# A transformer layer with routed experts: an early activation table, single weight waits, and a new order for the last attention group

## The chip, the cores and the metric

The kernel runs on one core of a Trainium2 chip. The core has TensorE (PE, products and transposes), VectorE (DVE), ScalarE (ACT), GpSimd (POOL) and SyncE (SP, which here only issues DMAs and waits); the engines run side by side and meet at semaphores. The metric is the time of one execution on the device, in microseconds.

## What is computed

An input of 4 sequences of 1,024 tokens with 256 numbers each goes through attention with 16 heads and then through one of eight expert networks for each token. All numbers are float32.

```python
# attention, on layernorm(x)
q, k, v = (proj(q_w), proj(k_w), proj(v_w))            # 16 heads of 16
scores = einsum('bhid,bhjd->bhij', q, k) / 4 + alibi   # causal
out = einsum('bhij,bhjd->bhid', softmax(scores), v)
x = x + out @ o_w
# experts, on y = layernorm(x)
eid = argmax(y @ centroids.T)
alpha = sigmoid(sum(y * centroids[eid]))
xln = layernorm(y) * ln_g[eid] + ln_b[eid]
ffn = relu(xln @ w1[eid] + b1[eid]) @ w2[eid] + b2[eid]
x = x + y + alpha * ffn
```

## The kernel before, in words

Tokens are taken in 8 chunks (`CH`) of 512, each 4 tiles (`TC`) of 128. Heads are taken in 16 groups (`NG`): 4 sequences by 4 groups of 4 heads. Each engine has its own program, and its instructions run in the order in which they are written there; the semaphores alone tie the programs together. All order that matters below was written out by hand.

**The chunks.** For each chunk, x is loaded by SP, VectorE takes means and variances (`row_sums`), GpSimd the inverse deviation (`inv_std`), VectorE normalises, TensorE transposes (`turn`), ScalarE copies the transposed tokens from PSUM (`copy_xt`), and TensorE multiplies them with the q and k weights (L1961, four pieces) and the v weights (`project_v`, L1948). ScalarE, VectorE and GpSimd cut each q and k piece in three bf16 parts; VectorE's share is `residual_part` (L1272), and in its program `normalise` of the next chunk stands ahead of the residuals of this one. Chunk 0 is special: its tokens are transposed tile by tile, VectorE copies one half of them from PSUM (L1317) and ScalarE the other (`copy_xt(1, 0)`, L946), and TensorE waits for both, and for all three weight matrices on one semaphore, before its first product. SP issues 20 transfers in one row before the third chunk's x.

**The groups.** For each group n, a loop of 12 steps (`NS`) goes over the pairs of query half and key tile. A step computes scores (`exp_scores`), ScalarE takes their exponential (L1024), GpSimd zeroes what is not causal on the diagonal (`select_causal`, L826, steps 0 to 3 and 8 to 11), and two steps later TensorE multiplies with the values (`values`, L1724). The scores of group n + 1 are computed in between, for their maxima. When half a group is complete, ScalarE copies its result (`copy_o`), TensorE transposes it (`turn_output`), ScalarE copies that (`copy_turned`), VectorE takes reciprocals of the sums (`sum_reciprocals`) and GpSimd multiplies (`attention_out`, L818). When a chunk has all its heads, TensorE transposes the result again (`turn_attention`, copied by `copy_at`, L975), multiplies it with the output weights (`project`, L1755), and VectorE adds x (`residual`, L1333). Norm, choice of expert (`pick`, L1356 and after it), place of each token in its expert's list (`rank`, L1790, copied by `copy_rank`, and `fill_list`, L1808) and storing the packed token rows to DRAM (`store_packed`) follow. Six of the eight chunks are worked through all this inside the groups; the last two, chunks 6 and 7, follow the last group (n = 15).

**PSUM banks.** Small results share three banks in turn. `ring_jobs` lists all jobs in TensorE's order; each job waits until the job three places ahead of it has been read. The order in TensorE's program and this list must agree.

**The first expert tiles.** The first three tiles of 128 tokens (`FIRST`) come from the lists of the chunks that are already complete, and run while chunks 6 and 7 are still being placed. GpSimd gathers their token rows (`gather_first`, L835), TensorE transposes them (`turn_first`), ScalarE scales them (`scale_first`, L1118), and the steps `up_first` (L2010), `copy_first` (L1125), `turn_inner_first`, `rectify_first` (L1131) and `down_first` (L2027) follow, written in between the last chunks' work. The expert's number is read from a table at run time by each engine that needs it. VectorE's `pick(7)` may only start when the store of packed chunk 5 has landed, as it writes into the same buffer; ScalarE issues that store, behind both `copy_at(7)`. After the rank product of chunk 7, ScalarE's program goes on with `copy_rank(7)`, the sums of chunk 6, their store, `pack_norm(7)` (L1082), `copy_first(1, 0)`, the sums of chunk 7 and their store, on whose landing all later gathers wait.

**The other tiles.** 36 tiles (`LATE`) follow in a loop: `up` (L2091), `down` (L2101), the gather of a later tile and the store of this one.

SP loads the weights of the eight experts, 2 MB each, during and after the last groups; the loads for experts 5 and 6 wait until the last `values` is done, that for expert 7 until the last `turn_output` is.

Of the kernel before, what the change touches and what calls it, by code (L numbers as in the profile page):

```python
# [21 lines left out]
P = 128  # L22
# [76 lines left out]
def ring_jobs():  # L99

    yield "maxima", 0, 0
    for n in range(NG):
        one, two, three, four = (chunk_in(n, stage) for stage in range(4))
        is_last = n == NG - 1
        for s in range(NS):
            if not is_last:
                for h in range(HG):
                    yield "chunk", n + 1, (s, h)
            if s == 0:
                yield "maxima", n, 1  # L110
            if s == 1 and two is not None:
                yield "proj", two, 1
            if s == OUT_TURN[1] and n > 0:
                yield "out", n - 1, 1
            if s == 5 and four is not None:
                yield "list", four, 0
            if s == 5 and three is not None:
                yield "rank", three, 0
            if s == 6 and not is_last:
                yield "maxima", n + 1, 0  # L120
            if s in (7, 9) and one is not None:
                yield "at", one, s // 8
            if s == OUT_TURN[0]:
                yield "out", n, 0
            if s in (8, 9) and two is not None:
                yield "yt", two, s - 8
            if s == 10 and two is not None:
                yield "affT", two, 0
            if s == 10 and is_last:
                yield "at", CH - 2, 0  # L130
            if s == 11:
                if one is not None:
                    yield "proj", one, 0
                if two is not None:
                    yield "aff", two, 0
                if is_last:
                    yield "at", CH - 2, 1
            if is_last and s in FIRST_JOBS:
                yield FIRST_JOBS[s], 0, 0
    yield "proj", CH - 2, 0  # L140
    yield "proj", CH - 2, 1
    yield "rank", CH - 3, 0
    yield "out", NG - 1, 1
    yield "at", CH - 1, 0
    yield "at", CH - 1, 1
    yield "proj", CH - 1, 0
    yield "proj", CH - 1, 1
    yield "yt", CH - 2, 0
    yield "yt", CH - 2, 1
    yield "affT", CH - 2, 0  # L150
    yield "aff", CH - 2, 0
    yield "yt", CH - 1, 0
    yield "yt", CH - 1, 1
    yield "affT", CH - 1, 0
    yield "aff", CH - 1, 0
    yield "rank", CH - 2, 0
    yield "list", CH - 3, 0
    yield "rank", CH - 1, 0
    yield "count", CH, 0
    yield "list", CH - 2, 0  # L160
    yield "ends", CH, 0
    yield "table", CH, 0
    yield "list", CH - 1, 0
    yield "ids", CH, 0
# [39 lines left out]
def layer_kernel(nc, x, wq, wk, wv, wo, cent, ln_g, ln_b, w1, b1, w2, b2,  # L204
# [6 lines left out]
    def sem(name):  # L211
        return ctx.enter_context(nc.semaphore(name))

    with ctx:
# [131 lines left out]
        ps = ctx.enter_context(nc.psum_tensor("ps", [P, 8, HALF], F32))  # L346


        weights_in = sem("weights_in")
        ident_in, tabs_in = sem("ident_in"), sem("tabs_in")  # L350
        CONSTS = 13
        const_in = sem("const_in")
# [106 lines left out]
        def after(eng, s, value):  # L459

            if not (isinstance(value, int) and value <= 0):
                eng.wait_ge(s, value)
# [114 lines left out]
        def _(sp):  # L577
# [6 lines left out]
            sp.dma_start(x_in[:, 0, 2:TC], head[:, 2:TC]).then_inc(x_got[0], 16)  # L584
            sp.dma_start(identF[:, :], ident).then_inc(ident_in, 16)
            for i, w in enumerate((wq, wk, wv)):
                sp.dma_start(wqkv[:, i], w.rearrange("(c p) n -> p c n", p=P)).then_inc(weights_in, 16)
            load_x(0, 1)
            for at, t in ((0, b1), (E * FC, ln_g), (E * (FC + DC), ln_b), (E * (FC + 2 * DC), cent)):
                rows = t.rearrange("e (c p) -> (e c) p", p=P)  # L590
# [119 lines left out]
        def _(pool):  # L710
# [129 lines left out]
            def group(n, u):  # L840
# [3 lines left out]
                for s in range(NS):  # L844
# [15 lines left out]
                    if two is not None:  # L860
# [9 lines left out]
                            pack(pool, two, (0, 1))  # L870
                        if s >= 8 and not is_last:
                            pack(pool, two, (s - 6,))
                    if is_last and s in (9, 10):
                        gather_first(s - 9)
                    if three is not None:
                        if s == 6:
                            find_places(pool, 0, link, three)
# [62 lines left out]
        def _(act):  # L940
# [94 lines left out]
            def chunk(k, b, f):  # L1035
# [33 lines left out]
                    copy_xt(k + 2, 1 - f)  # L1069
                copy_v(1)  # L1070

            copy_xt(1, 0)
            chunks_of(chunk)
            groups_of(group)
# [60 lines left out]
            copy_aff(CH - 3)  # L1135
            copy_at(CH - 2, 1)
            copy_o(NG - 1, 1)
            copy_rank(CH - 3)
            copy_turned(NG - 1, 1)
            act.wait_ge(first_table_s, 1)  # L1140
            scale_first(0)
            copy_at(CH - 1, 0)
# [63 lines left out]
        def _(dve):  # L1206
# [276 lines left out]
            for i in range(5):  # L1483
                pick(CH - 3, i)
            residual(CH - 2, 0)
            residual(CH - 2, 1)
            sum_reciprocals(NG - 1, 1)
            row_stats(CH - 2)
            row_means(CH - 2)
            make_y(dve, CH - 2)  # L1490
# [111 lines left out]
        def _(pe):  # L1602
# [25 lines left out]
                    if t == TC - 1:  # L1628
                        last.then_inc(xt_ready, 1)
            pe.wait_ge(xt_half_sb, 1)  # L1630
            pe.wait_ge(weights_in, 16 * 3)

            in_order = ring_jobs()

# [288 lines left out]
            def chunk(k, b, f):  # L1923
# [13 lines left out]
                    score_chunk(0, 0, (first + at) // HG, (first + at) % HG)  # L1937

                def project_v(w):
                    after(pe, v_sb, 2 * k + w - 1)  # L1940
                    if k == CH - 1 and w == 0:
                        pe.wait_ge(tab_sb, 1)
                    if k == CH - 2 and w == 1:
                        pe.wait_ge(mt_sb, 1)
                    for t in range(2):
                        for c in range(DC):
                            at = (2 * w + t) * P
                            mm = pe.matmul(ps[:, 6 + w, t * D:(t + 1) * D], xnT[:, f, c, at:at + P],  # L1948
                                           wqkv[:, 2, c, :], start=(c == 0), stop=(c == DC - 1))
                        if t == 1:  # L1950
                            mm.then_inc(v_ready, 1)
                        early_scores(8 + 2 * w + t)

                pe.wait_ge(xt_sb, 2 * k + 2)
                for i in range(4):
                    m = (i % 2) * P
                    after(pe, resid_s, 4 * k + i - 3)
                    if k > EARLY and i < 2:
                        pe.wait_ge(max_s, first - 1 + i)
                    for c in range(DC):  # L1960
                        mm = pe.matmul(ps[:, 2 + i, :], wqkv[:, i // 2, c, m:m + P],  # L1961
                                       xnT[:, f, c], start=(c == 0), stop=(c == DC - 1))
                        if c == DC - 1:
                            mm.then_inc(qk_ready, 1)
                        early_scores(2 * i + c)
                    if k == CH - 2 and i == 1:
                        pe.wait_ge(v_sb, 2 * k)
                        turn_maxima(0, 0)
                    if k == CH - 1 and i == 0:
                        pe.wait_ge(tabs_in, 16 * 4)  # L1970
                        pe.wait_ge(v_sb, 2 * k - 1)
                        transpose(ps[:, 6, 0:TABS], tabs[0:TABS, :], TABS).then_inc(tab_ready, 1)
# [9 lines left out]
            pe.wait_ge(resid_s, 4 * CH)  # L1982
            groups_of(group)
            values(NG - 1, 0, NS - 2)
            project(CH - 2, 0)
            values(NG - 1, 0, NS - 1)
            project(CH - 2, 1)
            rank(CH - 3)
            pe.wait_ge(first_table_s, 1)
# [48 lines left out]
                mm.then_inc(et_ready, 1)  # L2038

            turn_first(0)  # L2040
            turn_output(NG - 1, 1)
            turn_attention(CH - 1, 0)
            turn_attention(CH - 1, 1)
            project(CH - 1, 0)
# [13 lines left out]
            turn_affinity(CH - 1)  # L2058
            rank(CH - 2)
            fill_list(CH - 3)  # L2060
            rank(CH - 1)
            count_rows()
            down_first(0, 0)
            down_first(0, 1)
            up_first(1, 0)
            fill_list(CH - 2)
# [109 lines left out]
```

## Time and profile before

| | |
|---|---|
| median of 3 runs | 947.86 us (946.99 to 948.75) |
| the profiled execution | 950.27 us, span 948.5 us |
| mean granted TensorE clock | 0.995 |
| PE busy | 908.2 us (96%) |
| DVE busy | 637.9 us (67%) |
| ACT busy | 532.4 us (56%) |
| POOL busy | 447.3 us (47%) |

The span reaches from the first to the last instruction; the time of the execution has a little more around it. Busy time of PE is that of pipelined products and says less than the waits ahead of them. The chunks take the first 113 us, the groups the time to about 629, the last chunks and first expert tiles that to about 683, and the loop of tiles the rest. A granted clock of 1.00 is 2.4 GHz, 0.50 is 1.2 GHz.

### The profile page before, as it was taken

How to read it: one execution, taken by the hardware profiler on the slowest of the kernel's cores; microseconds unless marked ns; L12 is line 12 of the kernel's file. 1: busy time of each engine (PE TensorE's matmuls, PEld its weight loads, DVE VectorE, ACT ScalarE, POOL GpSimd, SP SyncE). 2: the span in 40 equal slices, each digit the busy share in tenths (PEclk: the TensorE clock that was granted, in tenths of full speed). 3: DMA queues.
4: the chain of work that ended last, by engine and by line, in shares of the span. 5: the costliest groups of instructions: out<-in, count | busy, mean ns of one | idle time of the engine just before them, and what ended most of it. 6: DMA issues, size and time to landing. Idle time of an engine off the chain costs nothing.

```text
span 948.5 us, 19173 instructions
## 1 busy us (share of the span) xinstructions
PE 908.2 (96%) x6079; PEld 544.1 (57%) x6080; DVE 637.9 (67%) x2066; ACT 532.4 (56%) x912; POOL 447.3 (47%) x757
## 2 busy tenths in 40 slices
PE   8999999999999999999999999988999999999998
PEld 4655533333343444433433443455699999999997
DVE  4578788889888888888788888437544344434443
ACT  3554567667666666667567567645543444344342
POOL 4544422332257576667676685756322232232221
PEclk9999999999999999999999999999999999999999
DMA  7887556533652663455446423799211111111100
GB/s 241 193 244 145 150 67 70 69 38 37 87 70 41 97 69 60 78 69 78 80 50 97 82 29 73 252 337 284 91 48 51 40 53 52 49 41 51 45 23 4
DMA packets 68031, 88.57 MB, mean 93 GB/s; under 512 B 9916, under 2 KB 52271, under 8 KB 67763
## 3 DMA queue, kind: packets, MB, share of 16 engines
q1 hardware_dynamic: 60852, 71.36, 38.9%
q0 software_dynamic: 4992, 12.61, 4.5%
q10 hardware_dynamic: 2112, 3.68, 1.4%
q8 instruction: 38, 0.62, 0.3%
q14 instruction: 37, 0.30, 0.1%
HBM read 63.88 MB, written 26.10 MB: 95 GB/s over the span
## 4 chain that ended last, share of the span: by engine, by line
PE 80%; DVE 12%; POOL 2%; issue 2%; DMA 2%; ACT 1%; POOLq 0%; ACTq 0%; DVEq 0%
PE ps L2091 14%; PE ps L2101 13%; PE ps L1684 13%; PE ps L1724 13%; PE ps L1705 10%; DVE ps L1242 6%; PE ps L1961 5%; PE ps L1604 4%; PE ps L1755 2%; PE ps L1948 2%; DVE mx L1245 2%; DMA packed_tokens<-arena 2%; PE ps L2027 1%; DVE st L1339 1%; DVE arena L1227 1%
## 5 line engine op out<-in xcount | busy, mean ns | idle before, releaser
L1024 ACT ACTIVATE arena<-ps 128x1024 f32<-128x1024 f32 (+3 forms) x384 | 295.7, 813 | 113.3 <-PE ps L1705 111.5
L1242 DVE CUSTOM_DVE_ANT_0 ps<-ps,mask_home 128x512 f32<-128x512 f32 (+3 forms) x512 | 240.8, 513 | 39.2 <-PE ps L1684 36.9
L1684 PE MATMUL ps<-arena 99*128 99x512 bf16 (+3 forms) x768 | 229.1, 330 | 17.9 <-DVE mx L1242 10.4
L1684 PEld LDWEIGHTS ps<-arena 99*128 99x128 bf16 x768 | 73.0, 96 | 206.0 <-DVE mx L1242 84.7
L1705 PE MATMUL ps<-arena 102*128 102x512 bf16 (+3 forms) x768 | 188.1, 326 | 0.1
L1245 DVE TENSOR_REDUCE mx<-ps 128x1 f32<-128x512 f32 x256 | 165.6, 686 | 31.6 <-PE ps L1684 29.6
L1724 PE MATMUL ps<-arena 128*32 128x512 f32 (+3 forms) x1536 | 163.6, 498 | 0.0
L826 POOL TENSOR_SCALAR_AFFINE_SELECT arena<-arena 128x512 f32<-128x512 f32 x128 | 81.4, 636 | 151.0 <-ACT arena L1024 150.0
L2091 PEld LDWEIGHTS ps<-arena 128*128 128x128 f32 x1152 | 134.3, 192 | 1.9
L2091 PE MATMUL ps<-arena 128*128 128x128 f32 x1152 | 134.4, 275 | 0.0
L2101 PE MATMUL ps<-arena 128*128 x576 | 130.3, 379 | 0.0
L1176 ACT ACTIVATE arena<-ps,tabT 128x128 f32<-128x128 f32 x144 | 41.0, 368 | 149.0 <-PE ps L2091 149.0
L908 POOL DMA_INDIRECT arena<-packed_tokens,ids x36 | 37.5, 1041 | 171.2 <-DVE arena L1583 157.3
L2101 PEld LDWEIGHTS ps<-arena 128*128 128x128 f32 x576 | 106.6, 190 | 13.1
L1563 DVE TENSOR_SCALAR arena<-ps,tabT 128x128 f32<-128x128 f32 x144 | 40.6, 344 | 94.4 <-PE ps L2091 94.3
L1705 PEld LDWEIGHTS ps<-arena 102*128 102x128 bf16 x768 | 68.5, 98 | 33.7 <-ACT arena L1024 4.4
L1242 DVE DVE_READ_ACCUMULATOR2_ANT mx<- 128x1 f32 x512 | 71.9, 140 | 0.0
L1184 ACT COPY arena<-arena 128x2048 f32 x36 | 68.3, 1900 | 4.2 <-DMA packed_tokens<-arena 2.2
L1604 PE MATMUL ps<-identF,arena 128*128 128x128 f32 x417 | 63.8, 275 | 6.5 <-POOL arena L818 3.2
L1961 PE MATMUL ps<-arena 128*128 128x512 f32 x128 | 62.5, 610 | 2.0 <-ACT arena L946 2.0
L1724 PEld LDWEIGHTS ps<-arena 128*32 128x32 f32 x1536 | 30.2, 108 | 57.3 <-issue 40.2
L1604 PEld LDWEIGHTS ps<-identF,arena 128*128 128x128 f32 x417 | 49.2, 141 | 17.2 <-POOL arena L818 3.7
(216 smaller groups left out, 937.9 us busy)
## 6 DMA issues: line engine op xcount, KB each, us to landing
arena<-qk_parts SPq DMA_DIRECT2D x192, 128.0 KB
arena<-in_L_ffn_w_dram SPq DMA_DIRECT2D x16, 1024.0 KB, 11.8
qk_parts<-arena SPq DMA_DIRECT2D x32, 384.0 KB, 3.7
arena<-in_L_attn_x_dram SPq DMA_DIRECT2D x14, 512.0 KB, 5.0
packed_tokens<-arena SPq DMA_DIRECT2D x5, 1026.0 KB, 8.9
packed_tokens<-arena ACTq DMA_DIRECT2D x3, 1026.0 KB, 6.5
arena<-mrows SPq DMA_DIRECT2D x96, 4.0 KB, 1.7
b2r<-in_L_ffn_b_dram SPq DMA_DIRECT2D x1, 1024.0 KB
```

What stands on the lines that cost most here:

```text
L826: pool.affine_select(out=block_cols, in_=block_cols, pattern=[[0, HG], [1, P]], compare_op=ALU.is_ge, fill=0.0, base=0, channel_multiplier ...
L1024: act.activation(probs[s % 3][:, 2 * p:2 * p + 2, c:], ps[:, 2 * p:2 * p + 2, c:], ACT.Exp).then_inc(exp_s, 1)
L1184: act.copy(first[:, u], w_cols[:, bass.ds(e * EACH, DC * F)]).then_inc(first_s, 1)
L1242: dve.tensor_tensor_reduce(src, src, maskF[:, HALF - w:], 1.0, LOW, ALU.add, ALU.max, dst).then_inc(max_s, 1)
L1245: dve.tensor_reduce(dst, src, AX, ALU.max).then_inc(max_s, 1)
L1604: return pe.transpose(dst, src, identF[0:rows, 0:rows])
L1684: pe.matmul(ps[:, score_bank(n, s, h), 0:chunk_cols(s)], q_aug[u][0:KS, t // 4, h, (t % 4) * P:(t % 4 + 1) * P], k_aug[u][0:KS, h, c * HAL ...
L1705: mm = pe.matmul(ps[:, h, c:], k_aug[u][0:KE, h, kt * P:(kt + 1) * P], q_aug[u][0:KE, half, h, c:], start=True, stop=not (s in DIAG and st ...
L1724: mm = pe.matmul(ps[32 * h:32 * h + 32, 6, c:], v_grp[u][:, kt, h, :], probs[s % 3][:, h, c:], start=(kt == 0), stop=(s in (3, NS - 1)))
L1961: mm = pe.matmul(ps[:, 2 + i, :], wqkv[:, i // 2, c, m:m + P], xnT[:, f, c], start=(c == 0), stop=(c == DC - 1))
L2091: mm = pe.matmul(ps[:, 1 + b // 4, b % 4 * P:(b % 4 + 1) * P], first[:, u, c * F + b * P:c * F + (b + 1) * P], eT[:, u, c], start=(c == 0) ...
L2101: mm = pe.matmul(ps[:, 5 + u, 0:D], hT[:, b], w_cols[:, bass.ds(e * EACH + (DC * F + b * D), D)], start=(b == 0), stop=(b == FC - 1))
```

## The change

Four places are edited.

1. ScalarE's program now begins with a wait for `onesB`, which GpSimd fills at the start, and a copy of one column, so that the compiler puts the table load there. The three weight matrices get a semaphore each, and TensorE waits for each one ahead of the first product that uses it, in chunk 0 only.
2. In the last group, GpSimd issues the gathers of the first two expert tiles at steps 10 and 11 and not at 9 and 10.
3. After the last group, TensorE does both remaining `values` ahead of `project(6, 0)`, and `turn_output(15, 1)` between the two projections, not after `turn_first(0)`. The ring's list, ScalarE's `copy_turned` and VectorE's `sum_reciprocals` move along.
4. `down_first(0, 0)` moves ahead of `rank(7)` and `count_rows`.

```diff
@@ ring_jobs
     yield "proj", CH - 2, 0
+    yield "out", NG - 1, 1
     yield "proj", CH - 2, 1
     yield "rank", CH - 3, 0
-    yield "out", NG - 1, 1
     yield "at", CH - 1, 0
@@ semaphores, SP
-        weights_in = sem("weights_in")
+        weights_in = [sem(f"weights_in{i}") for i in range(3)]
-                sp.dma_start(wqkv[:, i], ...).then_inc(weights_in, 16)
+                sp.dma_start(wqkv[:, i], ...).then_inc(weights_in[i], 16)
@@ GpSimd, group
-                    if is_last and s in (9, 10):
-                        gather_first(s - 9)
+                    if is_last and s in (10, 11):
+                        gather_first(s - 10)
@@ ScalarE
+            act.wait_ge(ones_s, 1)
+            act.copy(affT[:, 0:1], onesB[:, 0:1])
             copy_xt(1, 0)
...
             copy_o(NG - 1, 1)
+            copy_turned(NG - 1, 1)
             copy_rank(CH - 3)
-            copy_turned(NG - 1, 1)
             act.wait_ge(first_table_s, 1)
@@ VectorE
             residual(CH - 2, 0)
+            sum_reciprocals(NG - 1, 1)
             residual(CH - 2, 1)
-            sum_reciprocals(NG - 1, 1)
@@ TensorE
             pe.wait_ge(xt_half_sb, 1)
-            pe.wait_ge(weights_in, 16 * 3)
...  project_v
+                    if k == w == 0:
+                        pe.wait_ge(weights_in[2], 16)
...  chunk, ahead of each of the four q and k pieces
+                    if k == 0:
+                        pe.wait_ge(weights_in[i // 2], 16)
...  after the groups
             values(NG - 1, 0, NS - 2)
+            values(NG - 1, 0, NS - 1)
             project(CH - 2, 0)
-            values(NG - 1, 0, NS - 1)
+            turn_output(NG - 1, 1)
             project(CH - 2, 1)
             rank(CH - 3)
...
             turn_first(0)
-            turn_output(NG - 1, 1)
             turn_attention(CH - 1, 0)
...
             fill_list(CH - 3)
+            down_first(0, 0)
             rank(CH - 1)
             count_rows()
-            down_first(0, 0)
             down_first(0, 1)
```

## Rows read from the trace of the kernel before

**Rows 1.** Page of the profile, chain that ended last, by engine, whole run

```profile
PE 80%; DVE 12%; POOL 2%; issue 2%; DMA 2%; ACT 1%; POOLq 0%; ACTq 0%; DVEq 0%
```

**Rows 2.** Chain in order of time, first 60 us, summed by line

```profile
by line: PE ps L1961 51.9%; PE ps L1948 23.0%; PE ps L1604 6.9%; DMA arena<-in_L_attn_x_dram 4.8%; ACT L946 2.1%; issue 2.0%; DVE st L1305 1.3%; POOL rstd L777 1.2%; POOL rstd L773 1.2%; ACT arena L946 1.0%; DVE arena L1272 0.9%; PE ps L168
```

**Rows 3.** Timeline (start us, us, engine, line, work, [idle <- releaser]): first tiles

```profile
8.14 1.28 ACT L946 ACT_TABLE_LOAD   x1 [8.00 <-PE ps L1604]
8.20 0.69 DVE L1317 COPY arena<-ps 128x512 f32<-128x512 f32 x1 [0.53 <-PE ps L1604]
10.17 8.80 PE L1961 MATMUL ps<-arena 128*128 128x512 f32 x16 [2.00 <-ACT arena L946]
...
22.35 1.41 DVE L1213 BATCH_NORM_STATS2 st<-arena 128x6 f32<-128x256 f32 x4 [1.93 <-DMA arena<-in_L_attn_x_dram]
32.70 1.08 ACT L950 COPY arena<-ps 128x512 f32<-128x512 f32 x2
34.33 7.03 PE L1961 MATMUL ps<-arena 128*128 128x512 f32 x16
```

**Rows 4.** Timeline, last group, steps 9 and 10

```profile
622.92 1.09 ACT L1024 ACTIVATE arena<-ps 128x512 f32<-128x512 f32 x2
623.51 1.34 POOL L835 DMA_INDIRECT gat<-packed_tokens,ids  x1 [0.31 <-issue]
...
625.48 0.62 POOL L818 TENSOR_TENSOR arena<-turned,rec 128x256 f32<-128x256 f32 x1
626.15 0.65 PE L1604 MATMUL ps<-identF,arena 128*128 128x128 f32 x4 [1.77 <-POOL arena L818]
```

**Rows 5.** Timeline, projections of chunk 6 to that of chunk 7

```profile
629.19 1.99 PE L1755 MATMUL ps<-wo_home,arena 128*128 128x256 f32 x8
631.47 1.99 PE L1755 MATMUL ps<-wo_home,arena 128*128 128x256 f32 x8
...
635.41 0.91 ACT L1118 ACTIVATE eT_first<-ps,tabT 128x128 f32<-128x128 f32 x2 [0.61 <-issue]
635.74 1.09 PE L1604 MATMUL ps<-identF,arena 128*128 128x128 f32 x8 [1.46 <-POOL arena L818]
636.44 1.07 ACT L975 COPY arena<-ps 128x512 f32<-128x512 f32 x2
636.93 0.37 ACTq L1102 DMA_DIRECT2D packed_tokens<-arena  x1
637.56 3.72 PE L1755 MATMUL ps<-wo_home,arena 128*128 128x256 f32 x16 [0.73 <-ACT arena L975]
```

**Rows 6.** Timeline, first expert tiles

```profile
651.21 2.17 ACT L1131 ACTIVATE arena<-ps,tabT 128x128 f32<-128x128 f32 x8 [0.50 <-issue]
...
652.83 0.19 DVE L1356 TENSOR_REDUCE arena<-affs 128x4 f32<-128x32 f32 x1 [1.66 <-DMA packed_tokens<-arena]
654.68 0.19 PE L1790 MATMUL ps<-cumB,onesB 128*128 128x32 bf16 x1 [2.38 <-DVE cumB L536]
655.62 5.40 PE L2027 MATMUL ps<-arena 128*128 x16 [0.56 <-issue]
657.71 1.71 ACT L1082 ACTIVATE arena<-arena,small 128x256 f32<-128x256 f32 x4 [0.53 <-ACT arena L1092]
662.78 0.58 ACT L1125 COPY arena<-ps 128x512 f32<-128x512 f32 x1 [3.37 <-PE ps L2010]
...
667.99 3.72 PE L2027 MATMUL ps<-arena 128*128 x16 [0.55 <-ACT arena L1131]
```

**Rows 7.** Windows: busy us by engine (instructions), granted clock, DMA share, GB/s

```profile
11.00:12.00 1.00, 1.00 (x2) 0.33 (x1) 0.81 (x6) 0.00 (x0) 0.07 (x1) 0.50 0.82 302
...
656.00:660.00 4.00, 4.00 (x13) 3.17 (x12) 3.86 (x16) 2.89 (x7) 2.81 (x3) 0.57 0.89 310
```

**Rows 8.** DMA issues of the whole run: KB each, median us to landing

```profile
gat<-packed_tokens,ids POOLq DMA_INDIRECT x1, 5.1
```

**Rows 9.** DMA queues from 636 to 653 us: packets, MB, share of 16 engines

```profile
q1 hardware_dynamic: 2660, 4.39, 82.0%
```

More of the change, by code:

```diff
@@ L586, in _ @@
             for i, w in enumerate((wq, wk, wv)):
-                sp.dma_start(wqkv[:, i], w.rearrange("(c p) n -> p c n", p=P)).then_inc(weights_in, 16)
+                sp.dma_start(wqkv[:, i], w.rearrange("(c p) n -> p c n", p=P)).then_inc(weights_in[i], 16)
             load_x(0, 1)
```

## The prediction, made before the changed kernel was run

> **What bounds the kernel now.** I read the page first, for its chain of work that ended last: TensorE carries four fifths of it [rows 1]. So an edit pays where TensorE waits, or where its clock is down, and hardly elsewhere. Then I read the chain in order of time at the two places that the diff touches, and beside it the timeline there.
>
> At the start the reader is to see ScalarE's table load as a piece of that chain, the line of `copy_xt` with 2.1% of the first 60 us [rows 2]. The timeline shows why: ScalarE sits idle 8.00 us, loads its table for 1.28 us, copies, and only then does TensorE begin, at 10.17. VectorE copied the other half from 8.20 to 8.89 [rows 3].
>
> At the end of attention, three idle stretches of TensorE are to be seen. The first, 1.77 us, ends when GpSimd delivers the attention product, and GpSimd was late because a gather of 1.34 us stood ahead of it [rows 4]. The second, 1.46 us, is the same product for the last half group [rows 5]. The third, 2.38 us, is the wait for VectorE's last expert choice, which itself waited for the store of packed chunk 5 to land [rows 6]. Behind that idle time the granted clock fell to half: the sixteen products of `down_first(0)` took 5.40 us, the same sixteen for tile 1 took 3.72 us [rows 6, 7].
>
> **The first tile.** The load moves to a place where ScalarE had nothing to do: its cover is the 8.00 us of idle time, and without it 1.28 us would return [rows 3]. Behind the added wait for `onesB` only `copy_xt(1, 0)` is queued. ScalarE's copy then starts at 8.14, and by ScalarE alone TensorE could start at 10.17 - 1.28 = 8.89. VectorE's copy ends just there and becomes the last; with 0.14 us for the handover (an estimate) TensorE starts at 9.03: at most 1.14 us. The five single weight waits cost nothing and give nothing: what released this start was ScalarE's line and not the weights [rows 3].
>
> What is late next? VectorE must normalise chunk 2 before it takes the residuals of chunk 1, and chunk 2's x landed at 22.35, after VectorE had idled 1.93 us for it; that load's issue does not move. The eviction of chunk 1 hangs on it, and ends with the ScalarE copy from 32.70 to 33.78; TensorE's chunk 2 starts at 34.33 [rows 3]. With that copy unmoved and 0.14 us behind it, the gain is 34.33 - 33.92 = 0.41 us; evictions packed a little closer (0.17 us, my estimate from the 0.5 to 0.6 us spacings of chunk 1) make 0.58. Bounds 0.4 and 1.14; I take 0.6, as the copy's row is the nearest. The half clock just after the start [rows 7] may vanish too, 2.00 us of idle becoming some 0.9, but what it gives is swallowed by the same wait.
>
> **The last group.** *Gathers one step later.* The select of step 10 can start when its exponential is done, 624.01, not after the gather; product and transpose follow 0.8 us sooner (625.35 for 626.15) [rows 4]. Both gathers now stand behind work that is wanted; the last select, formerly behind gather 1, waits behind gather 0, which ends near 627.0, when the last exponential is due (about 627.2, by the same 0.8 us): cost 0. Gather 0 starts near 625.6 and lands 5.1 us later [rows 8], or 6.4 if counted from the end of its 1.34 us: 630.7 to 632.0. `turn_first(0)`, the one that waits for it, comes near 633.0. Past that, each microsecond costs one.
>
> *Values and output sooner.* `values(15, 0, 11)` (0.43 us, an estimate from the gap between the two projections) now precedes `project(6, 0)`, which begins near 628.65 instead of 629.19. Output's four transposes (about 0.45 us) follow it, then the second projection at 631.05. The output's copy, reciprocal and product (1.9 us as before, from the transposes to 635.74) are ready near 632.3, under the second projection: the 1.46 us wait is gone. What is late next is ScalarE: behind the second projection come the rank product and its copy (to 633.4), the exponential for alpha, 0.61 us of reading the expert, and the scaling at 634.15; the first `copy_at(7)` stood 1.03 us after that scaling's start, so 635.2 for 636.44. Projection 7 moves 637.56 to 636.3, and the store of chunk 5, queued behind the copies on ScalarE, 636.93 to 635.7 [rows 5]. All that follows moves by 1.24. The banks turn in another order: the second transpose of chunk 7 now waits for `residual(6, 1)`, due near 633.2 when TensorE gets there at 633.3: 0 to 0.1 us. SP's weight loads 5, 6 and 7 go out some 3 us sooner, as their semaphores do; they queue on SP's ring alone.
>
> *First tile's product sooner.* The list product ended at 654.68 - 2.38 = 652.30 and now ends at 651.06; half of the rectifying (1.09 us from 651.21) is done by then too. Reading the expert takes 0.56 us, half of 3.72 us takes 1.86: `down_first(0, 0)` ends at 653.48. The rank product could begin, with the store 1.24 us sooner, at 653.44; it begins at 653.48 for 654.68. From there to the next product 0.94 us, then 1.86 at full clock since no long idle stretch precedes it: 656.28 for 661.02. The copy of `up_first(1, 0)` came 1.76 us after that end: 658.04 for 662.78. But ScalarE itself finishes `pack_norm(7)` 4.74 us after the rank product: 658.22 [rows 6]. So 4.5 us, made of 1.86 (work in idle time), 1.68 (clock) and 1.20 (all sooner), less 0.2 lost to ScalarE. Behind it ScalarE's pack, the last store, the rectifying and the tile loop run in a fixed row; the loop of 36 tiles is not touched.
>
> A rule beside the store's row. The store, issued at 636.93, held VectorE until 652.83 [rows 5, 6], while SP's ring carried weights: 2,660 packets in 17 us [rows 9], where the store has 512 rows of 2,052 bytes. The Trainium skill (DMA: Bandwidth & Descriptors, Queues, rings and completion order) says that each DMA engine takes its rings in turn, packet by packet. By equal turns from the issue on, 512 packets beside 512 would be through in well under that time, an estimate; the trace's five to one disagrees over the whole stretch. By the rule an earlier store lands at least as much sooner, and the sum stays, since `down_first(0, 0)` is by then what the rank product follows; it only makes the slower rival below less likely.
>
> **Sum.** The profiled execution took 950.27 us with a span of 948.5, so 1.77 lie around it. 950.27 - 0.6 - 4.5 = 945.2. Its time is 2.41 above the median of the runs shown, 947.86; the same 5.1 off the median give 942.8, which I predict.
>
> **Rivals.**
> *A. The clock falls in projection 7.* In the new order TensorE idles from about 634.5 to 636.3, some 1.8 us in one piece. For it: 2.00 and 2.38 us of idle were followed by half clock; against it: 1.77 us was not, nor 1.46 with 0.73 close behind [rows 3 to 7]. Projection 7 then takes up to 1.68 us more, ends at 641.7 where it ended at 641.28, and the list product ends 0.44 later too, at 652.74; product, rank and ScalarE follow at 655.16 and 659.9, a gain of 2.9, with the start 3.5: 944.4. The Trainium skill (TensorE: Matmul & The Clock Gate, Part 1) says that what sets this clock runs free of the kernel's start, so that slow stretches can fall differently from run to run; two slow stretches in one profile can't show that.
> *B. The store lands when it did.* If the stream of weights and not the issue sets its landing, the rank product stays at 654.68 and ScalarE is free at 659.42: 3.3, with the start 3.9: 944.0.
> *C. Slower: the store lands later.* Weights 5 to 7 stand in the rings some 3 us sooner, and the store may wait for more of them. The rank product came 1.85 us after VectorE's start on the landed store, ScalarE's `pack_norm(7)` ended 4.74 after that; the whole gain, the start's 0.6 included, is lost from a landing at 656.8 on (before: 652.83 at the latest), and at 660 the time is 951.1 [rows 6]. For it: nearly 16 us for a store of 1 MB, while weights moved 4.39 MB [rows 9]. Against: the DMA engines were 0.89 busy from 656 to 660, after this store had landed (in part with the next one), so it did not have to wait for the end of what stood in the rings [rows 7].
> *D. Little comes of it.* Gather 0 lands late, or ScalarE and VectorE hold up the moved products more than worked out; a gain of some 1.5 us: 946.4.
>
> **How the numbers follow.** Chances: the forecast 0.50, A 0.26, B 0.10, D 0.09, C 0.05. The likeliest alone spans 941.6 to 943.9. The range holds the forecast, A and B: up to 945.9, and down to 941.3, with the start's 1.14 instead of 0.6 (0.5 less), the whole 0.8 us of the select arriving at the projection (0.3 less), and half the spread of the runs shown. A measurement of this kernel tells about 0.2% (1.9 us) from no change. Faster: forecast, A, B and a little of D, 0.87; within: D and part of C, 0.09; slower 0.04.
>
> **What would show it.** ScalarE's table load near 1 us and the first `ps` product of L1961's kind near 9.0, but chunk 2 only some 0.6 sooner. GpSimd's gather behind the product, the transpose 0.8 us sooner relative to its exponential. No idle stretch over 1 us ahead of the last rank product, no half clock in `down_first(0)`. If half clock shows in projection 7 instead, it is A; if the store of chunk 5 lands no sooner, B or C. I am wrong if chunk 2 starts no sooner, or if the tile loop begins less than 3 us sooner after the last group's end.

## The result, and the profile after

The changed kernel took 945.33 us (median of 7 runs, 943.84 to 945.96) beside 948.72 us for the kernel before on the same chip: a ratio of 0.9962, 95% interval 0.9951 to 0.9973, so 2.6 to 4.6 us less. Run once more beside three experiments it stood at 0.9976 (0.9963 to 0.9988), 1.1 to 3.5 us less. The forecast was 942.8, from a gain of 5.1. The direction, the range and most steps held; by the two ratios, 3.6 and 2.3 us, some 1.5 to 2.8 of the gain went missing. In the profiles it is the landing of the last store that holds the loop and not rival A, though A's sign is there; over the runs the clock seems to have a share too.

The profiled execution took 945.96 us, span 944.2, granted clock 0.997. Its chain by engine has 2 points less of TensorE than [rows 1], and transfers and ScalarE in their place:

```profile
PE 78%; DVE 12%; ACT 2%; issue 2%; DMA 2%; POOL 1%; SPq 1%; ACTq 0%; POOLq 0%; DVEq 0%
```

The start, in the timeline (columns as in [rows 3]):

```profile
0.82 1.28 ACT L1073 ACT_TABLE_LOAD   x1 [0.67 <-PEq L2170]
8.12 0.58 ACT L946 COPY arena<-ps 128x512 f32<-128x512 f32 x1 [5.82 <-PE ps L1606]
8.92 7.13 PE L1966 MATMUL ps<-arena 128*128 128x512 f32 x16 [0.78 <-DVE arena L1319]
22.06 1.41 DVE L1215 BATCH_NORM_STATS2 st<-arena 128x6 f32<-128x256 f32 x4 [2.94 <-DMA arena<-in_L_attn_x_dram]
33.35 7.13 PE L1966 MATMUL ps<-arena 128*128 128x512 f32 x16 [0.55 <-ACT arena L950]
```

Against [rows 3], the table load has left the chain, TensorE begins 1.25 us sooner, VectorE's copy is the last to release it, and the first product runs at full clock. Chunk 2 then waits for ScalarE's copy, which stands behind VectorE's wait of 2.94 us for its x, and gets 0.98 of that.

The last group, TensorE (answers to [rows 4 to 6]):

```profile
624.40 0.66 PE L1606 MATMUL ps<-identF,arena 128*128 128x128 f32 x4 [0.98 <-POOL arena L818]
627.48 1.99 PE L1756 MATMUL ps<-wo_home,arena 128*128 128x256 f32 x8
634.81 5.41 PE L1756 MATMUL ps<-wo_home,arena 128*128 128x256 f32 x16 [1.60 <-ACT arena L975]
651.43 1.99 PE L2033 MATMUL ps<-arena 128*128 x8 [1.11 <-ACT arena L1133]
653.26 0.18 PE L1791 MATMUL ps<-cumB,onesB 128*128 128x32 bf16 x1
653.57 1.99 PE L2033 MATMUL ps<-arena 128*128 x8
655.40 1.88 PE L2016 MATMUL ps<-arena,eT_first 128*128 x4
669.11 3.70 PE L2016 MATMUL ps<-arena,eT_first 128*128 x8 [0.41 <-issue]
675.46 3.72 PE L2033 MATMUL ps<-arena 128*128 x16 [0.78 <-ACT arena L1133]
```

The wait for the attention product has gone from 1.77 to 0.98 us. Projection 7 begins 2.75 sooner but runs in part at half clock. The rank product has no wait of its own any more, and `down_first(0)` is two halves of 1.99 in place of 5.40. VectorE's last choice of experts no longer waits for the store of chunk 5 (timeline of VectorE):

```profile
649.56 0.19 DVE L1358 TENSOR_REDUCE arena<-affs 128x4 f32<-128x32 f32 x1 [0.45 <-ACT affs L988]
```

From here on compare ScalarE (first the kernel before, from 657 on, then after):

```profile
657.21 0.37 ACTq L1102 DMA_DIRECT2D packed_tokens<-arena  x1
665.37 0.37 ACTq L1102 DMA_DIRECT2D packed_tokens<-arena  x1
672.54 3.70 ACT L1184 COPY arena<-arena 128x2048 f32 x2 [2.23 <-DMA packed_tokens<-arena]
```

```profile
633.47 0.38 ACTq L1104 DMA_DIRECT2D packed_tokens<-arena  x1
655.78 0.37 ACTq L1104 DMA_DIRECT2D packed_tokens<-arena  x1
657.89 0.56 ACT L1127 COPY arena<-ps 128x512 f32<-128x512 f32 x1
660.46 0.37 ACTq L1104 DMA_DIRECT2D packed_tokens<-arena  x1
669.13 3.70 ACT L1186 COPY arena<-arena 128x2048 f32 x2 [3.63 <-DMA packed_tokens<-arena]
672.74 0.58 ACT L1127 COPY arena<-ps 128x512 f32<-128x512 f32 x1
```

`copy_first(1, 0)` comes 4.89 us sooner (657.89 for 662.78), the last store is issued 4.91 sooner, but ScalarE's next long work, the weight copies of `lay_first` that wait for this store, only 3.41 sooner. The third tile's copy stands behind them (672.74), and TensorE's third down product behind that. The chain of waits over 625 to 700 us now runs through the transfer:

```profile
660.46 7.80 DMA packed_tokens<-arena
```

The page's row of DMA issues tells the same of ScalarE's three stores, at the median 6.5 us from issue to landing before and now:

```profile
packed_tokens<-arena ACTq DMA_DIRECT2D x3, 1026.0 KB, 9.9
```

### The profile page after: what moved, and what is told of

Its sections match the earlier page's. It is cut to its first block, busy times and chain, and to the rows that moved or that the text cites. A ratio compares the mean times of both kernels' runs of the same rounds, so it can differ in the third digit from the quotient of the medians.

```text
span 944.2 us, 19174 instructions
## 1 busy us (share of the span) xinstructions
PE 907.7 (96%) x6079; PEld 543.8 (58%) x6080; DVE 637.9 (68%) x2066; ACT 532.0 (56%) x913; POOL 447.1 (47%) x757
## 4 chain that ended last, share of the span: by engine, by line
PE 78%; DVE 12%; ACT 2%; issue 2%; DMA 2%; POOL 1%; SPq 1%; ACTq 0%; POOLq 0%; DVEq 0%
PE ps L2096 14%; PE ps L1725 14%; PE ps L2106 13%; PE ps L1685 13%; PE ps L1706 10%; DVE ps L1244 6%; PE ps L1606 4%; PE ps L1756 3%; PE ps L1966 3%; DVE mx L1247 2%; PE ps L1951 2%; DMA arena<-in_L_attn_x_dram 1%; DVE arena L1229 1%; DMA packed_tokens<-arena 1%; DVE arena L1274 1%
```

## Experiments

One ruler serves for all profiles. From the first product of the tile loop to the end of the span it is 265.2 us in all fourteen (before: 948.5 - 683.30; after: 944.2 - 679.01), so the loop's start decides. "Gap" is from the third tile's up product to its down product: 5.57 us where nothing but its own copies stands between, more where the last store or a gather does. All are starts in us, from the timelines; "projection 7" has its duration beside it:

| kernel | ratio to before (95%) | projection 7 | second tile up | last two stores issued | weight copies | third tile up | gap | loop |
|---|---|---|---|---|---|---|---|---|
| before | 1 | 637.56, 3.72 | 660.86 | 657.21, 665.37 | 672.54 | 674.18 | 5.57 | 683.30 |
| after | 0.9962 (0.9951-0.9973) | 634.81, 5.41 | 655.40 | 655.78, 660.46 | 669.13 | 669.11 | 6.35 | 679.01 |
| a_again | 0.9976 (0.9963-0.9988) | 635.10, 3.72 | 654.27 | 654.65, 659.33 | 669.54 | 669.01 | 6.85 | 679.41 |
| e1 | 0.9988 (0.9972-1.0004) | 638.01, 3.72 | 658.83 | 656.98, 663.34 | 671.58 | 672.06 | 5.85 | 681.47 |
| e2 | 0.9981 (0.9968-0.9994) | 635.60, 3.72 | 654.86 | 655.24, 659.92 | 670.69 | 668.66 | 8.36 | 681.55 |
| e3 | 0.9974 (0.9965-0.9984) | 633.62, 5.41 | 655.01 | 654.01, 659.51 | 667.21 | 668.25 | 5.57 | 677.37 |
| e4 | 0.9983 (0.9974-0.9992) | 637.48, 3.72 | 656.40 | 656.76, 661.45 | 669.61 | 671.17 | 5.57 | 680.29 |
| e5 | 0.9970 (0.9960-0.9980) | 634.37, 3.72 | 653.27 | 653.65, 658.33 | 670.85 | 667.41 | 10.22 | 683.12 |
| e6 | 0.9958 (0.9945-0.9971) | 633.39, 3.72 | 653.64 | 654.02, 658.71 | 667.93 | 667.65 | 6.61 | 677.81 |
| e7 | 0.9995 (0.9986-1.0005) | 634.44, 3.72 | 653.71 | 654.09, 658.77 | 667.63 | 668.00 | 8.10 | 680.83 |
| e11 | 0.9963 (0.9950-0.9976) | 634.13, 3.72 | 653.58 | 653.96, 658.65 | 673.21 | 667.72 | 5.58 | 676.85 |
| e12 | 0.9972 (0.9960-0.9983) | 633.60, 3.72 | 657.19 | 652.50, 661.70 | 676.00 | 670.51 | 5.57 | 679.64 |
| e13 | 0.9950 (0.9937-0.9962) | 634.12, 3.72 | 654.09 | 654.28, 658.96 | 674.53 | 669.05 | 5.57 | 678.17 |
| e14 | 0.9943 (0.9931-0.9956) | 632.79, 3.72 | 653.34 | 653.11, 657.84 | 673.31 | 667.82 | 5.58 | 676.95 |

A profile is one execution: that of after is the longest of its seven runs and that of e5 the longest of its eight, while those of e3 and e11 are the shortest of theirs. So the starts show what waits for what; what a kernel gains is read from the ratios.

Two theories stood against each other. One: the half clock in projection 7 took the missing gain. Two: the last store did, which holds the weight copies, and with them the third tile and the loop.

**The parts alone.** Each of the four takes or leaves whole parts of the diff; nothing new is added.

e1_start_only (before, with the table load and the single waits):

> The kernel before with only the part at the start: ScalarE's table loaded ahead of its first copy, and the weights of q, k and v awaited one by one. The trace of after shows the product of chunk 2 at 33.35 in place of 34.33 and group 15 earlier by 0.95. If the two parts of the change simply add up, this kernel is faster than before by 0.9 to 1.0 us, its last group is moved as a whole, and projection 7 stays at full clock (16 products in 3.72). The rival: a lead of the start is lost again behind a transfer of the last group (the store of chunk 5 or the weights), and under 0.3 us is left.

It gave 948.56 us beside 949.83; its interval includes no change. In the profile chunk 2 starts at 33.36, as expected, but a half-clock stretch fell into the last group (granted clock 0.50 from 627 to 629 us; `project(6, 0)` took 2.31 for 1.99), and projection 7 began 0.45 us later than in before; the loop began 1.83 sooner all the same, as `down_first(0)` had full clock this time (3.72). The two parts do about add up (0.0012 and 0.0019 beside 0.0038 and 0.0024), which these intervals can't show better.

e2_end_only (the change, without those two edits):

> The change without its part at the start. Theory: the part in the last group is worth what the profiles show from group 15 to the tile loop, 4.3 less 0.95, so 3.3 us by the profiles and 2.4 to 2.8 us by the medians; projection 7 runs at half clock again (5.4 in place of 3.72) because TensorE still waits for ScalarE ahead of it. Rival: the half clock is only where an unlucky start put it; then projection 7 takes 3.7 here, and the kernel comes to within 0.3 us of the change with all its parts.

948.27, a gain of 0.6 to 3.0 us, which holds the expected 2.4 to 2.8 but is 1.6 by the medians. The half clock did not come to projection 7, as the rival had it, and yet the loop began 2.54 us later than in after, of which 0.79 stood at projection 7 already. What held it is to be seen here, ScalarE and TensorE in the timeline:

```profile
670.69 3.70 ACT L1184 COPY arena<-arena 128x2048 f32 x2 [5.84 <-DMA packed_tokens<-arena]
677.02 4.70 PE L2028 MATMUL ps<-arena 128*128 x16 [0.33 <-ACT arena L1131]
```

ScalarE stood 5.84 us for the store; TensorE, kept waiting behind it, ran the third down product partly at half clock.

e3_product_late and e4_product_only, which take the one edit

```
             fill_list(CH - 3)
-            rank(CH - 1)
-            count_rows()
             down_first(0, 0)
+            rank(CH - 1)
+            count_rows()
```

out of the change, and alone into the kernel before:

> The change with the first tile's down product put back behind the rank of chunk 7 and the row count. Theory: this product is then no longer in the gap of 1.1 to 3 us that TensorE has while VectorE picks chunk 7, so the 1.99 us of each half comes behind the rank: up product of the second tile later by about 2 us, but the time is only 0.3 to 1.5 us longer than the change, since the copy of the third tile waits for the last store (landing at about 668.3) and not for TensorE. Rival: no store holds it, then the whole 2 us and what the clock loses show, and the time is within 1.2 us of before.

> The kernel before with only the first tile's down product ahead of the rank of chunk 7. Before, that product ran at half clock (5.40 for 8) behind a long idle stretch. Theory: the product moves into the idle time, the second half then runs at full clock, and the second tile's up product comes sooner by 3 to 3.6 us; how much of it is left at the tile loop depends on the last store: with the store as the limit 1.0 to 2.5 us, without it 3 us or more. Rival: the wait for the pick moves on and the half clock with it, and under 1 us is left.

e4 gained 0.8 to 2.5 us by its ratio: the expected 1.0 to 2.5 by medians (2.0), the loop 3.0 sooner in the profile, of which 1.68 is the clock of `down_first(0)`, two halves of 1.99 for 5.40 (the sixteen products, not eight). These 3.0 are the size expected without the store as a limit, and in this profile it was none (gap 5.57). In e3 the late product ran at full clock anyway (3.72 for 16), and its loop began 1.64 us *sooner* than after's, with a gap of 5.57: the store landed in time. Counted from projection 7, at half clock in both, the second tile comes 0.80 later than in after (21.39 for 20.59), the loop 0.45 sooner (43.75 for 44.20). The expected 2 us at the second tile were 0.80. Its median, 946.62, is that of the change in the next set, 946.61, beside another set of runs of before. So in these two profiles the edit saves TensorE time, and the store takes it back.

**The clock or the store.** The change itself again, and three edits of it.

> The changed kernel as it is, beside the three that follow. The runs so far spread over 7 us with the granted clock (0.992 to 1.0), and the half-clock stretch of one kernel's profile was found in another place in the next. If the stretch in projection 7 belongs to this order of work, it stands in projection 7 again (5.4 for 16 products); if it is a matter of the execution, it is in another place or not there. Gain over the kernel before: 2.5 to 3.9 us.

This run tells the two apart, as far as two profiles can. The same kernel, with the same 1.60 us of idle time, had projection 7 at full clock, and its loop began 0.40 us *later*:

```profile
635.10 3.72 PE L1756 MATMUL ps<-wo_home,arena 128*128 128x256 f32 x16 [1.60 <-ACT arena L975]
654.27 1.88 PE L2016 MATMUL ps<-arena,eT_first 128*128 x4
659.33 0.37 ACTq L1104 DMA_DIRECT2D packed_tokens<-arena  x1
662.83 3.72 PE L2033 MATMUL ps<-arena 128*128 x16 [0.79 <-ACT arena L1133]
669.54 3.70 ACT L1186 COPY arena<-arena 128x2048 f32 x2 [4.48 <-DMA packed_tokens<-arena]
675.86 3.71 PE L2033 MATMUL ps<-arena 128*128 x16 [0.78 <-ACT arena L1133]
```

The second tile's up product came 1.13 us sooner than in after; by the third tile's only 0.10 was left, as TensorE's two waits in between were 0.88 and 0.79 us where after had 0.68 and 0.20, the second for ScalarE; and the gap of 6.85 for 6.35, the store's, made a loss of it. Of the fourteen profiles eight have 1.60 us of idle time (1.59 in e7) ahead of projection 7, and two of these the half clock in it. The Trainium skill (TensorE: Matmul & The Clock Gate, Part 1) says that what sets the clock runs free of the kernel's start; the two profiles of one kernel fit that, and don't prove it.

e5_x_early:

```
+            sp.wait_ge(xn_s, 1)
+            load_x(1, 0)
             b2row = b2.rearrange(...)
...
-                if b < B - 1 and k != 3:
+                if b < B - 1 and k not in (0, 3):
```

> The change with the load of chunk 2's first tile issued ahead of the rows of constants on SyncE, as soon as its buffer is free. Theory: the start is held by this load alone, which landed at 22.06; it lands 1 us or more sooner, product 2 starts before 32.6 in place of 33.35, and the kernel gains another 0.5 to 1.2 us on the change. Rival: the normalising or ScalarE's evictions bound the start behind it, or the rows of constants, now later, hold something else: no gain, under 0.3 us either way.

946.33, not to be told from the change beside it. In its profile, the longest of its runs (950.06), products 1 to 3 follow each other without a wait (21.85, 33.05, 44.24), but product 0 ran partly at half clock (8.83 us), so that product 2 missed the expected 32.6; the store took 11.64 us in the chain, and the third down product ran in part at half clock behind it (5.64): loop at 683.12. In this execution the lead of the start was there at projection 7 (0.73 us on a_again) and was lost at the store.

e6_copies_first:

```
-            scale_first(0)
             copy_at(CH - 1, 0)
             copy_at(CH - 1, 1)
+            scale_first(0)
             store_packed(CH - 3)
```

> The change with ScalarE's two copies for projection 7 ahead of its scaling of the first expert tile. Theory one, the idle 1.60 us ahead of projection 7 brings the half clock, and the half clock costs its 1.7 us at the end: projection 7 starts at 633.6 to 634.0 in place of 634.81 and takes 3.7; the last group's up products come 2 to 2.8 us sooner and the kernel gains 1.5 to 2.5 us on the change. Theory two, the last store sets the start of the tile loop: the up products come sooner, but copy of tile 2 still waits until 668 to 669, and the gain is under 0.7 us.

944.95, 1.66 below the change by the medians of one set, which is theory one's size; the intervals overlap. In the profile projection 7 starts behind 0.68 us of idle, 1.71 sooner than in a_again, of which 0.80 is the start's (chunk 2 at 32.87 for 33.67), and the loop 1.60 sooner, the weight copies at the early end of what theory two had. The other 0.91 at projection 7 is the copies' own. All five of its runs, and the ten of e13 and e14 that share this edit, had a granted clock of 0.998 to 1.000; of 19 runs of after, a_again and e11, without it, seven had 0.997 or less. In a_again itself the three runs at 1.000 took 945.16 to 946.36 us, the three at 0.996 or 0.997 took 946.86 to 948.86. So over the runs the clock seems to count, though not in the pair of profiles. Where it fell in those seven is known for one alone, the profile of after (projection 7).

e7_weights_later:

```
             load_weights(5)
+            for e in range(FIRST + 1, 6):
+                sp.wait_ge(w_in[e], 32)
+                sp.sem_inc(w_ready, 1)
+            for f in range(2):
+                sp.wait_ge(pk_out[f], 16 * CH // 2)
             load_weights(6)
-            sp.wait_ge(ot_ready, 2 * NG)
             load_weights(7)
-            for e in range(FIRST + 1, E):
+            for e in range(6, E):
```

> The change with the loads of the weights of experts 6 and 7 held back until the last store of packed tokens has landed. The store then has the DMA engines nearly for itself. Theory two, the last store sets the start of the tile loop: it takes 4 to 5 us in place of 7.8, the copies of tile 2 start at 665 to 666 in place of 669.13, and the kernel gains 1 to 2.5 us on the change, until TensorE's own work binds. Theory one, the clock: store 5 and 7 land sooner, the loop does not start sooner by more than 0.5 us, and the half clock in projection 7 stays.

Slower than the change by 2.3 us, 948.87, and neither theory's number. The held-back weights met the gather of the loop's first tile, which took 6.62 us and held TensorE (chain, then timeline):

```profile
668.67 6.62 DMA arena<-packed_tokens,ids
```

```profile
675.34 0.69 PE L1610 MATMUL ps<-identF,arena 128*128 128x128 f32 x2 [2.20 <-DMA arena<-packed_tokens,ids]
676.10 4.89 PE L2037 MATMUL ps<-arena 128*128 x16
```

But it settles what does not make the store slow. The packets of the last two stores ran from about 655 to 665 us with no packet of weights among them (queues from 654 to 667, as in [rows 9]):

```profile
q10 hardware_dynamic: 1056, 2.10, 64.6%
```

The weight copies came 8.86 us after the last store's issue, 8.67 in after. So my picture of a store that waits for weights fails. What differs from before is the store *ahead* of the last one, on the same queue. In before the last store was issued 8.16 us behind it; from 664 to 666 no packet moved, and then the last one had the queue to itself (queues from 666 to 671):

```profile
q10 hardware_dynamic: 528, 1.05, 68.5%
```

The weight copies followed 7.17 us after its issue. In the change it is issued 4.7 us behind, when 128 of the other's 528 packets had still to move (212 in a_again), and the copies follow after 8.67 us (10.21). Over the ten profiles where the weight copies wait for the stores (before to e7) this time is 7.2 to 8.9 us where at most 80 packets were left, 8.7 and 9.2 where 128 and 120 were, and 10.2 to 12.5 where 201 to 311 were. The Trainium skill (DMA: Bandwidth & Descriptors, Queues, rings and completion order) says that descriptors of one ring are taken in order, which fits a second store that is held by the rest of the first. That is read from the rows; a run with the stores on two queues was not made.

**Taking the store out of the way.** e11_lay_later; the copies and the rectifying of the third tile don't need the stores, only the weight copies do:

```
+            copy_first(2, 0)
+            rectify_first(2, 0)
             for f in range(2):
                 act.wait_ge(pk_out[f], 16 * CH // 2)
             lay_first(0, 0)
             lay_first(1, 1)
-            copy_first(2, 0)
-            rectify_first(2, 0)
```

> The change with one swap on ScalarE: its copy and rectifying of the third expert tile's hidden values go ahead of the wait for the last stores and of the two weight copies for the tile loop. Theory two, the wait for the last stores (669.13 and 669.54 in two profiles of the change) holds the third tile and with it the start of the loop: the third tile's down product comes at 674.0 to 674.4 in place of 675.46 and 675.86, where the gather of the loop's first tile holds it next, the loop starts at 677.6 to 678.0, and the kernel gains 1.0 to 1.6 us on the change. Rival: the weight copies, now later, hold the loop's first product instead, and the gain is under 0.4 us or a loss.

```profile
667.72 3.70 PE L2016 MATMUL ps<-arena,eT_first 128*128 x8 [0.40 <-issue]
669.80 0.58 ACT L1127 COPY arena<-ps 128x512 f32<-128x512 f32 x1 [5.94 <-PE ps L2016]
673.21 3.70 ACT L1186 COPY arena<-arena 128x2048 f32 x2
673.30 3.72 PE L2033 MATMUL ps<-arena 128*128 x16 [0.22 <-ACT arena L1133]
676.85 3.73 PE L2096 MATMUL ps<-arena 128*128 128x128 f32 x32
```

The third tile's copy now waits for TensorE, and its gap is 5.58 as before the change; so in e12 to e14. The loop starts 2.56 us sooner than in a_again: 0.97 of that stood at projection 7, 0.32 more ahead of the third tile's up product, which the swap does not touch, and 1.27, the shorter gap, is the swap's. That shows the place of theory two: with the wait moved, the third tile does not stand for the stores any more. The median, 945.47, is 1.14 below that of a_again, the expected size, but beside another set of runs of before, and the ratios' intervals overlap. Two more pairs differ by the swap alone: e13 from e6 (0.9950 and 0.9958), and e12 from e3 (0.9972 and 0.9974), whose profile had no hold by the store. All three point the same way; none is clear of its interval, so the swap's worth in time is not settled.

e12_lay_product, the same with the down product put back:

> The same swap, with the first tile's down product put back behind the rank of chunk 7. With the store as the limit this move made little difference (946.62 with it undone, 946.61 with it, each about 3 us below before). Theory two: with the limit gone, what the move saves on TensorE counts, and this kernel is slower than the swap alone by 1 us or more. Rival: the move saves nothing on TensorE when the product runs at full clock anyway: within 0.5 us of the swap alone.

946.62, 1.15 more, with overlapping intervals. Its late product fell to half clock again, 6.50 for 3.72, behind two waits for VectorE of 1.35 and 0.96 us (the second, for its last choice, was 2.38 in before; e1 had 1.15 and 0.96, and full clock):

```profile
650.85 6.50 PE L2033 MATMUL ps<-arena 128*128 x16 [0.49 <-issue]
```

Counted from projection 7, its third tile came 3.32 us later than e11's; without the 2.78 of clock, 0.54. So the move of this product is worth about half a microsecond of work and, where the clock falls, 1.7 to 2.8 more. Late, it fell in two profiles of four (before, e12; not e1, e3); early, in none of ten.

e13_lay_copies and e14_lay_copies_x join e11 with e6, and with e5:

> The swap together with ScalarE's two copies for projection 7 ahead of its scaling of the first expert tile. The copies let projection 7 start at 0.68 us of idle in place of 1.60; with the store no longer the limit the whole of it reaches the loop: 0.5 to 1.0 us faster than the swap alone, 943 to 944.5 us beside a kernel before of 949.4, the fastest but for the next. Rival: the gather of the loop's first tile holds the loop as the store did, and it is within 0.3 us of the swap alone.

> The swap, the copies and the earlier load of chunk 2's first tile. That load alone let products 2 and 3 follow without a wait, though its product 0 ran partly at half clock; 0.3 to 1.0 us faster than the kernel without it if the start adds up with the end, and no difference if the half clock at the start comes with it each time.

944.33 and 943.92, ratios of 0.9950 and 0.9943. The order is the expected one; the step of 0.4 between them is inside the spread. e14 is the fastest: 4.2 to 6.5 us below before, an interval that holds the predicted gain of 5.1 and doesn't reach that of a_again, while it overlaps after's.

## Why the prediction was right and where it failed

**The start: right in the mechanism, mis-sized.** The load is free at 0.82, the single waits cost nothing, VectorE's copy releases TensorE, at 8.92 for the predicted 9.03. I took 0.6 us for what chunk 2 would keep, because I held ScalarE's copy ahead of it for unmovable. It followed TensorE, which ran without a wait from 23.14 to 34.33; x was not yet the limit there. Nor is it the only one after the change. In the nine profiles with the new start and the old loads, TensorE waits 0.42 to 1.82 us ahead of chunk 1, for ScalarE's copy of it, a wait that I had not foreseen; in four of them it waits 0.48 to 1.18 more ahead of chunk 2, whose x lands between 20.1 and 22.4, and in the other five chunk 2 follows without a wait. It started between 32.13 and 33.67: 0.7 to 2.2 us sooner.

**The gathers and the values: right.** The transposes stand 1.75 sooner, 0.80 past the start's 0.95, as worked out; gather 0 kept nobody waiting. Projection 7 gained 1.80 past the start where I had 1.24: the second projection came 0.35 sooner than worked out, and ScalarE's copy 0.80 after the start of its scaling, not 1.03.

**The store of chunk 5: right.** It was issued at 633.47 and VectorE's last choice waits for ScalarE and no longer for it; B and C fell. My five to one against equal turns was a reading too coarse: in before 8 of the store's packets moved up to 641 us, 4 us after its issue, and from 641 to 647 us 400 beside 399 of the weights, one for one. Queues from 642 to 643 us:

```profile
q1 hardware_dynamic: 66, 0.27, 65.6%
q10 hardware_dynamic: 66, 0.14, 35.1%
```

What held the store for its first 4 us, no row shows.

**The first tile's product: right.** 1.99 and 1.99, no idle stretch directly ahead of the rank product. As the store landed well ahead, VectorE's sum for the rank was done at 651.90, and the rank product now stands behind the first half until 653.26: the new wait of 1.11 us for the rectifying is paid there. `copy_first(1, 0)` is 4.89 sooner in after, 6.02 in a_again, where the forecast's 5.1 stood between. That 4.89 is so near is luck: projection 7 began 2.75 sooner where 1.84 was forecast, and then lost 1.69 to the clock.

**"Behind it ScalarE's pack, the last store, the rectifying and the tile loop run in a fixed row": the step that failed.** Of 4.89 and 6.02 us the loop got 4.29 and 3.89. The row was not fixed: ScalarE waits in it for the landing of the last store. That store was issued 4.91 and 6.04 us sooner, but now while the one ahead of it was still moving, and the weight copies that wait for it came only 3.41 and 3.00 sooner. The wait took 0.78 us in after and 1.28 in a_again (the gaps less 5.57); in a_again 0.85 had gone ahead of it, to TensorE's waits around the second tile, which I had not worked out either. Before the change the landing had no weight, as TensorE came late (gap 5.57). A store that I counted as work in a row was a limit of its own with a slack that I had not worked out.

**Rival A: its sign without its price.** The half clock came as it said, in the profile, and in that pair of profiles cost the loop nothing, for the store was what ended last. Over the runs of a_again and e6 it does seem to cost something. Its time, 944.4, is near what was measured, for another reason.

**The base.** I took the profiled execution's 5.1 off the median. Two half-clock stretches, the start's and `down_first(0)`'s, stood in that execution, and it was 2.4 us above its median; a run without one of them had less to give. That may explain a part of the difference between 4.3 us by the two profiles and 2.8 to 3.4 by medians; how large a part, the runs don't tell. The terms that I gave for the lower bound make 941.1, not 941.3.

## What to carry to other kernels

When an edit pulls a row of work forward, go through each wait behind it that ends on a transfer and work out its slack: what was harmless becomes the limit, and a transfer that is now issued while another is still moving on its queue may take longer than it did (here 8.67 and 10.21 us for 7.17). Put work that doesn't need a transfer ahead of the wait for it, as e11 does, before trying to make the transfer faster. And run the same kernel twice before giving a half-clock stretch a price.

## What the runs showed of the hardware

The half clock is not settled by a kernel's order alone. Two executions of one kernel had projection 7 at 5.41 and at 3.72 us behind the same 1.60 us of idle time; the start of the old order (2.00 us of idle) had it in three profiles of three, that of the new one (0.78) in one of eleven.

Two stores of 1 MB each, issued 4.7 us apart on ScalarE's queue, moved from about 655 to 665 us with no packet of weights among theirs (e7); a single one, in before from 666 to about 670 us, moved its 1.05 MB in about 4 us.
